# Means of the latents first in TensorE's step, and one routing block in place of two spread over three steps

## The chip, the cores and the metric

The kernel runs on one core of a Trainium2 chip (trn2). The metric is the device time of one execution in microseconds, taken as the median of several runs.

## What is computed

The input is x of 16 sequences (tiles) by 128 rows by 256 features, with a context of the same shape. Four blocks follow one another, each added to x through a gate. The change lies in the first and in the start of the second:

```
x = x + tanh(g_xattn[0]) * L0_xattn(layernorm(x), ctx)   # attention over 64 latents
x = x + tanh(g_ffn[0])   * L0_ffn(layernorm(x))          # 16 experts, top 2, and one shared expert
x = x + tanh(g_xattn[1]) * L1_xattn(layernorm(x), mask, ctx)
x = x + tanh(g_ffn[1])   * L1_ffn(layernorm(x))          # 16 experts, top 4, and a shared expert
```

In L0_xattn, of each tile:

```
theta_x = theta_w @ ctx + b;  phi_x, g_x = phi_w @ x + b, g_w @ x + b
p   = softmax(theta_x^T phi_x)
t_x = p @ g_x                                  # 64 latents x 256
h   = relu((t_x - mean(t_x)) * rsqrt(var(t_x) + eps) * gamma + beta)   # over all of the tile
out = out_w @ h + b + ctx
```

In L0_ffn the router takes the softmax of 16 logits of each row, picks the best two, and gives each row a place in the list of its experts; the shared expert is silu(x @ sWg) * (x @ sWu) @ sWd for all rows.

## The kernel before

The five engines run programs of their own, and the order of the work on each is written out by hand. The first attention is a loop of 26 steps (A_STEPS). In step i an engine goes through a list of pairs (lag, stage) and runs the stage on tile i - lag, if there is such a tile. The lags are LOAD 0, LATENTS 1, SCORES 2, TURN_P 3, WEIGH 4, MEAN 5, VAR 6, OUT 7, TURN_X 8, LOGITS 9 and RANK 10. So 11 tiles are in flight at once, and a tile passes from engine to engine by semaphores. Below, "step 12" is the step with i = 12.

What a tile meets, with the names of stages and the lines of the instructions in the profile:

- TensorE (PE): `latents` (L1552, L1554, behind two filler matmuls L1542), `scores` (L1570), `turn_g` (L1562), `turn_p` (L1580), `weigh` (L1592), `means` (L1608, two tiny matmuls that sum the latents' mean of one tile and the power of the tile before over the partitions), `lat_out` (L1619), then `turn_rows` (L1479) and `logits` (L1511, L1512) of the row-normalised result.
- VectorE (DVE): `maxes` (L1113), `sums` (L1120), `tx_stats` and `tx_aggregate` (L1124, L1130), then five small operations on the result of `means`: `tx_mean` (L1134), `tx_var` (L1153), `tx_deviation` (L1138), `tx_centred` (L1158) and `tx_square` (L1146); `tx_scaled` (L1164); `lat_add` (L1170, adds the output of `lat_out` to x), the second layernorm of that tile (L926, L932, L938 `row_eps(1)`, L945 `normalise(1)`), and `split_rows` (L956).
- ScalarE (ACT): `exps` (L731), `latents_out` (L711), `tx_out` (L751), `relu` (L756), `split_rows` (L673) and others.
- GpSimd (POOL): two powers with exponent -0.5, `row_rstd` (L579) and `lat_rstd` (L585), `add_context` (L593, L596), and the scatters of finished rows to their experts' lists (L608).

`logits` of four tiles (a block) share a PSUM bank with `means`, so `logits` first waits until DVE has read the results of `means` (`logits_bank_free`). When a block's fourth tile has its logits, DVE works out the routing in ten parts, r0[0] to r0[9] (L1004 to L1067), PE counts the ranks (`rank`, L1528) in the bank of `weigh`, and DVE turns them into places (`router_place`, L1092 to L1098). There are four blocks. Behind the loop PE runs the shared expert in four steps of 512 rows: `shared_gate_up` (12 matmuls, L1457 to L1459), `shared_down`; DVE's part is `shared_hidden` (L1242), the table of the experts' lists (`count_tiles`, `fill_table`, `take_table`), `shared_low`, `shared_add` (L1261). Then SP loads the experts' rows (L460), and PE turns them (L1733).

## Time and profile before

| What | Value |
|---|---|
| Median of 3 runs | 744.26 us (741.51 to 748.68) |
| The profiled execution | 744.77 us, span 743.0 us |
| Mean granted clock of TensorE | 0.88 of 2.4 GHz |
| PE busy | 563.8 us (76%) |
| DVE busy | 491.7 us (66%) |
| ACT busy | 309.7 us (42%) |
| POOL busy | 310.8 us (42%) |
| Chain that ended last | PE 50%, DVE 26%, issue 6%, DMA 6%, ACT 5%, POOL 3% of the span |

The profiled execution is one run of the program, 1.77 us longer than its span (what lies around it). The shares of busy time are means over the whole span; the first attention and the start of the shared expert, which the change touches, take the first 182 us of it. The three runs lie within 1% of each other.

### The profile page before, as it was taken

The numbers are of one execution on the slowest core, as the hardware profiler recorded it, in microseconds if no ns is written. First come the engines' busy times: TensorE is split into PE (matmuls) and PEld (weight loads), VectorE is DVE, ScalarE is ACT, GpSimd is POOL, SyncE is SP. The second block draws the span as 40 slices with busy tenths as digits, with TensorE's granted clock in tenths as the row PEclk, the third lists the DMA queues.
The fourth block names the chain that finished last, engine by engine and source line by source line (L and its number), as shares of the span: only waits on it lengthen the run. The fifth ranks groups of instructions, "written<-read, shape, count | busy, mean of one in ns | idle before, by whom it ended". The sixth has DMA issues, their size and how long they took to land.

```text
span 743.0 us, 13250 instructions
## 1 busy us (share of the span) xinstructions
PE 563.8 (76%) x3440; PEld 490.9 (66%) x3440; DVE 491.7 (66%) x1663; ACT 309.7 (42%) x720; POOL 310.8 (42%) x384
## 2 busy tenths in 40 slices
PE   3777897667878851689763799999599999999700
PEld 2545674456778750478652578888499999999600
DVE  4599886847545427977676788767455656555358
ACT  2677764122445430254421445444245454545300
POOL 3335345572355564531345787300024545454500
PEclk9899996569999985699975789999699999999955
DMA  7435301122564425400013356422234444444277
GB/s 248 168 129 180 118 1 45 51 103 82 163 197 146 146 100 201 157 1 2 30 58 112 128 168 221 132 64 68 60 90 135 131 132 129 131 131 133 78 305 274
DMA packets 57782, 91.97 MB, mean 124 GB/s; under 512 B 9328, under 2 KB 39984, under 8 KB 57712
## 3 DMA queue, kind: packets, MB, share of 16 engines
q1 hardware_dynamic: 46960, 61.35, 26.6%
q0 software_dynamic: 10752, 29.77, 10.5%
q8 instruction: 34, 0.56, 0.3%
q14 instruction: 36, 0.29, 0.1%
HBM read 54.90 MB, written 36.18 MB: 123 GB/s over the span
## 4 chain that ended last, share of the span: by engine, by line
PE 50%; DVE 26%; issue 6%; DMA 6%; ACT 5%; POOL 3%; SPq 2%; DVEq 0%; ACTq 0%; POOLq 0%
DVE x L1351 5%; PE pair_bank L1457 5%; PE gu_bank L1457 5%; PE gu_bank L1458 5%; PE gu_bank L1459 5%; PE pair_bank L1458 4%; PE pair_bank L1459 4%; PE bank L1733 3%; PE bank L1457 3%; PE bank L1458 3%; PE bank L1459 3%; DMA xs<-x_rows 2%; POOL rstd L579 2%; DVE bn L926 2%; DVE xn L945 2%
## 5 line engine op out<-in xcount | busy, mean ns | idle before, releaser
L631 POOL DMA_INDIRECT y_rows<-ysb,dst x128 | 122.8, 959 | 218.4 <-ACT ysb L803 194.9
L608 POOL DMA_INDIRECT x_rows<-xn,xidx x96 | 101.8, 1060 | 27.5 <-issue 27.2
L579 POOL TENSOR_TENSOR rstd<-ve,mhalf 128x1 f32<-128x1 f32 x64 | 34.9, 552 | 141.7 <-DVE ve L938 141.6
L1304 DVE TENSOR_TENSOR sT_lo<-bank,sT_hi 128x512 fp32r<-128x512 f32 (+1 forms) x64 | 37.9, 592 | 80.9 <-ACT sT_hi L810 80.7
L1457 PE MATMUL gu_bank<-w,sx_hi 128*128 x256 | 85.0, 332 | 2.6 <-DVE sx_lo L1287 1.7
L1458 PE MATMUL gu_bank<-w,sx_hi 128*128 x256 | 79.3, 310 | 0.0
L1459 PE MATMUL gu_bank<-w,sx_lo 128*128 x256 | 79.3, 310 | 0.0
L803 ACT ACTIVATE ysb<-pair_bank 128x512 f32<-128x512 f32 x64 | 38.2, 598 | 64.0 <-PE pair_bank L1788 37.0
L796 ACT ACTIVATE sgs<-gu_bank 128x352 f32<-128x352 f32 (+1 forms) x64 | 27.8, 434 | 71.7 <-PE gu_bank L1459 70.8
L1351 DVE SCALAR_TENSOR_TENSOR x<-yg,wj,x 128x256 f32<-128x256 f32 x96 | 42.1, 512 | 22.8 <-DMA yg<-y_rows 22.8
L1457 PE MATMUL pair_bank<-w,sT_hi 128*128 x128 | 41.3, 323 | 13.8 <-issue 8.0
L1457 PEld LDWEIGHTS gu_bank<-w,sx_hi 128*128 128x128 f32 x256 | 49.0, 192 | 3.9 <-issue 3.9
L1458 PEld LDWEIGHTS gu_bank<-w,sx_hi 128*128 128x128 f32 x256 | 49.2, 192 | 0.0
L1459 PEld LDWEIGHTS gu_bank<-w,sx_lo 128*128 128x128 f32 x256 | 49.0, 191 | 0.0
L1287 DVE TENSOR_TENSOR sx_lo<-bank,sx_hi 128x512 fp32r<-128x512 f32 x64 | 43.8, 684 | 5.1 <-ACT sx_hi L789 5.1
L1733 PE MATMUL bank<-ident,xs 128*128 128x128 f32 x256 | 39.8, 281 | 9.6 <-issue 6.0
L789 ACT ACTIVATE sx_hi<-bank 128x512 fp32r<-128x512 f32 x64 | 38.6, 605 | 15.3 <-PE bank L1733 15.2
L945 DVE TENSOR_SCALAR xn<-x,mv,rstd 128x256 f32<-128x256 f32 x64 | 31.5, 497 | 15.4 <-POOL rstd L579 14.0
L772 ACT ACTIVATE sh_hi<-sh_h 128x512 fp32r<-128x512 f32 x28 | 17.7, 632 | 57.0 <-DVE sh_h L1242 57.0
L1457 PEld LDWEIGHTS pair_bank<-w,sT_hi 128*128 128x128 f32 x128 | 24.3, 190 | 23.4 <-issue 22.3
L1457 PE MATMUL bank<-xT_hi,shw 128*128 128x512 f32 x96 | 39.4, 410 | 0.0
L1458 PE MATMUL bank<-xT_hi,shw 128*128 128x512 f32 x96 | 38.7, 403 | 0.0
(278 smaller groups left out, 1721.4 us busy)
## 6 DMA issues: line engine op xcount, KB each, us to landing
xs<-x_rows SPq DMA_DIRECT2D x128, 132.0 KB
yg<-y_rows SPq DMA_DIRECT2D x24, 512.0 KB, 7.6
w_raw<-ffn_w SPq DMA_DIRECT2D x17, 384.0 KB, 3.6
raw<-ffn_w SPq DMA_DIRECT2D x22, 256.0 KB, 2.8
x_rows<-zeros SPq DMA_DIRECT2D x2, 2112.0 KB, 13.2
sh_raw<-ffn_w SPq DMA_DIRECT2D x6, 384.0 KB, 6.1
x<-x_in SPq DMA_DIRECT2D x4, 512.0 KB, 7.8
y_rows<-ysb,dst POOLq DMA_INDIRECT x128
```

The lines of the kernel that those rows point to most:

```text
L579: pool.tensor_tensor(rstd[:, b:b + 1], ve[:, b:b + 1], mhalf[:, 0:1], ALU.pow)\
L608: pool.indirect_dma_start(x_rows[n], bass.IndirectOffsetOnAxis(ap=xidx[n][:, b, j:j + 1], axis=0), xn[n][:, b, :], None).then_inc(sent_ok[ ...
L631: pool.indirect_dma_start(y_rows[n], bass.IndirectOffsetOnAxis(ap=dst[:, s:s + 1], axis=0), ysb[n][:, i % 2, j * D:j * D + D], None).then_ ...
L789: act.activation(sx_hi[n][:, i % 2, :], bank[i % 2], ACT.Copy).then_inc(spa["hi"], 1)
L803: act.activation(ysb[n][:, i % 2, :], bank[6 + i % 2], ACT.Copy).then_inc(spa["y_sb"], 1)
L945: dve.tensor_scalar(xn[n // 2][:, b, 0:D], x[:, b, :], mv[:, b, 0:1], rstd[:, b:b + 1], ALU.subtract, ALU.mult).then_inc(norm[n]["xn"], 1)
L1287: dve.tensor_tensor(sx_lo[n][:, i % 2, :], bank[i % 2], sx_hi[n][:, i % 2, :].bitcast(F32), ALU.subtract).then_inc(spa["lo"], 1)
L1351: ins = dve.scalar_tensor_tensor(x[:, b, :], y, wj[n][:, b, j:j + 1], x[:, b, :], ALU.mult, ALU.add)
L1457: pe.matmul(to, w[0], xv[0], start=start, stop=False)
L1458: pe.matmul(to, w[0], xv[1], start=False, stop=False)
L1459: return pe.matmul(to, w[1], xv[0], start=False, stop=stop)
L1733: last = pe.transpose(bank[i % 2][:, o:o + P], xs[n][:, g % 3, j, c * P:c * P + P], ident[:])
```

## The change

Three things are moved; no instruction is added or removed on any engine but for waits.

1. On PE, `means` and `last_means` stand behind `turn_g` and ahead of `latents`, where they stood behind `weigh`. On DVE the five operations on their result stand right behind `maxes`, ahead of `lat_add`, where they stood behind `sums` and `row_eps(1)`; `tx_var` is ahead of `tx_mean`. On POOL `lat_rstd` is ahead of `row_rstd(1)`.
2. The routing of block 1 was spread as that of block 0 is: parts 0 to 4 in step 17, parts 5 to 9 in step 18, rank and places in step 19. Now only block 0 is; block 1 has all of them in step 17. The scatters of its rows may start in step 18 instead of 20.
3. The first `shared_gate_up` is cut in two. Its gate half stands in step 22, behind the last `lat_out`, and needs only the first four normalised tiles; its up half stands in step 24, behind the last `logits`, and ahead of the last `rank`.

```
@@ rank_lag @@
-            return RANK + 2 if blk < 2 else RANK
+            return RANK + 2 if blk < 1 else RANK
@@ POOL @@
-                for lag, stage in ((OUT, row_rstd(1)), (VAR, lat_rstd), (LOAD, two(row_rstd(0))),
+                for lag, stage in ((VAR, lat_rstd), (OUT, row_rstd(1)), (LOAD, two(row_rstd(0))),
...
@@ DVE, first_attention @@
-                        (LOGITS + 1, r0[2]),
+                        (VAR, tx_var), (MEAN, tx_mean), (LOGITS + 1, r0[2]), (MEAN, tx_deviation), (VAR, tx_centred),
+                        (MEAN, tx_square),
...
-                        (RANK + 2, of_blocks((0, 1), router_place(0))), (RANK, of_blocks((2, 3), router_place(0)))):
+                        (RANK + 2, of_blocks((0,), router_place(0))), (RANK, of_blocks((1, 2, 3), router_place(0)))):
@@ PE @@
-                    pe.wait_ge(norm[1]["lo"], NB)
+                    pe.wait_ge(norm[1]["lo"], PER if k == 0 else NB)
...
+            def first_up(b):
+                if b == NB - 1:
+                    shared_up(0, 0)
...
-                for lag, stage in ((SCORES, scores), (SCORES, turn_g), (LATENTS, latents), (OUT, lat_out),
-                                   (WEIGH, weigh), (MEAN, means), (MEAN + 1, last_means)):
+                for lag, stage in ((SCORES, scores), (SCORES, turn_g), (MEAN, means), (MEAN + 1, last_means),
+                                   (LATENTS, latents), (OUT, lat_out), (WEIGH, weigh)):
                     if 0 <= i - lag < NB:
                         stage(i - lag)
+                if i == NB + OUT - 1:
+                    shared_gate(0, 0)
                 for lag, stage in ((TURN_X, turn_rows(1, A_ROWS)), (LOGITS, logits(0, logits_bank_free)),
-                                   (TURN_P, turn_p), (RANK + 2, of_blocks((0, 1), rank(0, rank_bank_free))),
-                                   (RANK, of_blocks((2, 3), rank(0, rank_bank_free)))):
+                                   (TURN_P, turn_p), (LOGITS, first_up), (RANK + 2, of_blocks((0,), rank(0, rank_bank_free))),
+                                   (RANK, of_blocks((1, 2, 3), rank(0, rank_bank_free)))):
                     if 0 <= i - lag < NB:
                         stage(i - lag)
-            shared_gate_up(0, 0)
             table_count(0)
             shared_gate_up(0, 1)
```

DVE's instructions in step 12, before (nmx is the maximum, x the tile to which `lat_add` adds, lat_col and txmv_all the small columns of the latents' mean and power):

```order
L1113 TENSOR_REDUCE nmx<-pair_bank 128x2
L1170 SCALAR_TENSOR_TENSOR x<-bank,tg,x 128x256
L926 BN_STATS bn<-x 128x6
L932 BN_AGGR mv<-bn 128x2
L1120 RECIPROCAL rr<-rs 128x2
L938 TENSOR_SCALAR ve<-mv 128x1
L1134 COPY lat_col<-bank 64x1
L1153 TENSOR_SCALAR lat_col<-bank 64x1
L1138 TENSOR_TENSOR lat_col<-txmv_all,lat_col 64x1
L1158 SCALAR_TENSOR_TENSOR hu_all<-tx_78,lat_col,lnorm 64x256
L1146 SCALAR_TENSOR_TENSOR txmv_all<-lat_col,txmv_all 64x1
L1124 BN_STATS tx<-tx_76 64x6
```

and now:

```order
L1113 TENSOR_REDUCE nmx<-pair_bank 128x2
L1153 TENSOR_SCALAR lat_col<-bank 64x1
L1134 COPY lat_col<-bank 64x1
L1138 TENSOR_TENSOR lat_col<-txmv_all,lat_col 64x1
L1158 SCALAR_TENSOR_TENSOR hu_all<-tx_78,lat_col,lnorm 64x256
L1146 SCALAR_TENSOR_TENSOR txmv_all<-lat_col,txmv_all 64x1
L1170 SCALAR_TENSOR_TENSOR x<-bank,tg,x 128x256
L926 BN_STATS bn<-x 128x6
L932 BN_AGGR mv<-bn 128x2
L1120 RECIPROCAL rr<-rs 128x2
L938 TENSOR_SCALAR ve<-mv 128x1
L1124 BN_STATS tx<-tx_76 64x6
```

The five operations on the latents' columns have moved from behind `row_eps(1)` (L938) to ahead of `lat_add` (L1170); both places lie between `maxes` and `tx_stats`.

PE in a step of the same kind, before, from `turn_p` of one step to `means` of the next:

```order
L1580 MATMUL pair_bank<-ident,p_sb_73 128x128 x4
L1570 MATMUL pair_bank<-thph_70 128x256 x2
L1562 MATMUL gu_bank<-ident,thph_70 128x128 x2
L1542 MATMUL bank<-w_50 128x512 x2
L1552 MATMUL bank<-ctx_b,lw 128x256
L1554 MATMUL bank<-xn_54,lw 128x256
L1619 MATMUL bank<-hu_all,low 128x256
L1592 MATMUL gu_bank<-pT_sb_75,g_all 128x256 x2
L1608 MATMUL bank<-txmv_all,ones 64x2
```

and now:

```order
L1580 MATMUL pair_bank<-ident,p_sb_73 128x128 x4
L1570 MATMUL pair_bank<-thph_70 128x256 x2
L1562 MATMUL gu_bank<-ident,thph_70 128x128 x2
L1608 MATMUL bank<-txmv_all,ones 64x2
L1542 MATMUL bank<-w_50 128x512 x2
L1552 MATMUL bank<-ctx_b,lw 128x256
L1554 MATMUL bank<-xn_54,lw 128x256
L1619 MATMUL bank<-hu_all,low 128x256
L1592 MATMUL gu_bank<-pT_sb_75,g_all 128x256 x2
```

`means` has moved from the end of this stretch to the middle of it, ahead of everything that waits for `relu`.

PE at the last `logits` (step 24) and the last `rank` (step 25), as a piece of the difference; w_50 holds the shared expert's weights:

```order
 L1511 MATMUL bank<-rw,xT_hi_51 128x36
 L1512 MATMUL bank<-rw,xT_lo_53 128x18
+L1457 MATMUL gu_bank<-xT_hi_51,w_50 128x512
+L1458 MATMUL gu_bank<-xT_lo_53,w_50 128x512
+L1459 MATMUL gu_bank<-xT_hi_51,w_50 128x512
+L1457 MATMUL gu_bank<-xT_hi_51,w_50 128x512
+L1458 MATMUL gu_bank<-xT_lo_53,w_50 128x512
+L1459 MATMUL gu_bank<-xT_hi_51,w_50 128x512
 L1528 MATMUL gu_bank<-sel,tri 128x64
 L1530 MATMUL gu_bank<-cnt,ones_b 128x16 x4
```

The six matmuls of the first up half stand in the gap ahead of the last `rank`; the six of the gate half stand in the same way ahead of `turn_rows` of step 22.

## Rows read from the trace of the kernel before

**Rows 1.** Stages: busy PE, PEld, DVE, ACT, POOL; granted clock, DMA share, GB/s.

```profile
44.00:112.00 68.00, 57.27 (x311) 43.93 (x312) 62.14 (x225) 48.96 (x145) 29.58 (x46) 1.00 0.34 105
112.00:147.00 35.00, 22.35 (x92) 15.44 (x92) 26.05 (x133) 10.70 (x29) 20.04 (x25) 0.64 0.12 45
147.00:162.00 15.00, 8.64 (x36) 7.24 (x35) 7.32 (x40) 2.90 (x5) 11.67 (x13) 0.50 0.29 105
```

**Rows 2.** Waits, 66 to 148 us: who for whom, total, times, longest.

```profile
DVE x L1170 <- PE bank L1619: 8.6, 10, 1.8
...
PE bank L1511 <- DVE lat_col L1153: 5.7, 9, 1.7
```

**Rows 3.** Timeline of step 12: start, length, instruction, idle before.

```profile
83.52 0.48 DVE L1170 SCALAR_TENSOR_TENSOR x<-bank,tg,x 128x256 f32<-128x256 f32 x1 [0.72 <-PE bank L1619]
...
84.78 0.14 DVE L1134 COPY lat_col<-bank 64x1 f32<-64x1 f32 x1
84.80 0.48 ACT L751 ACTIVATE tx<-gu_bank,lb 64x256 f32<-64x256 f32 x1
...
85.09 0.26 PE L1511 MATMUL bank<-rw,xT_hi 128*128 128x36 f32 x1 [0.17 <-DVE lat_col L1153]
...
85.59 0.41 DVE L1124 BATCH_NORM_STATS2 tx<-tx 64x6 f32<-64x256 f32 x1
...
86.72 1.03 DVE L1164 SCALAR_TENSOR_TENSOR hu_all<-hu_all,lat_col,lnorm 64x256 f32<-64x256 f32 x1
86.74 0.73 POOL L596 TENSOR_TENSOR x<-x,ctx_b 128x256 f32<-128x256 f32 x1
```

**Rows 4.** Timeline, step 16 and the first lat_out of step 17.

```profile
110.32 0.55 POOL L579 TENSOR_TENSOR rstd<-ve,mhalf 128x1 f32<-128x1 f32 x1 [3.32 <-DVE ve L938]
...
110.83 0.54 POOL L585 TENSOR_TENSOR lat_col<-lat_col,mhalf 64x1 f32<-64x1 f32 x1
...
113.03 0.38 ACT L673 ACTIVATE xT_hi<-bank 128x256 fp32r<-128x256 f32 x1 [2.09 <-POOL x L596]
...
115.81 1.22 PE L1619 MATMUL bank<-hu_all,low 128*128 128x256 f32 x2 [3.17 <-ACT hu_all L756]
```

**Rows 5.** Timeline, steps 18 and 19: DVE and ACT.

```profile
123.14 0.48 DVE L1170 SCALAR_TENSOR_TENSOR x<-bank,tg,x 128x256 f32<-128x256 f32 x1 [1.76 <-PE bank L1619]
...
124.85 0.47 ACT L751 ACTIVATE tx<-gu_bank,lb 64x256 f32<-64x256 f32 x1 [2.54 <-PE gu_bank L1592]
...
127.63 0.46 DVE L1164 SCALAR_TENSOR_TENSOR hu_all<-hu_all,lat_col,lnorm 64x256 f32<-64x256 f32 x1
...
129.85 0.48 DVE L1170 SCALAR_TENSOR_TENSOR x<-bank,tg,x 128x256 f32<-128x256 f32 x1 [1.76 <-PE bank L1619]
...
133.70 0.46 DVE L1164 SCALAR_TENSOR_TENSOR hu_all<-hu_all,lat_col,lnorm 64x256 f32<-64x256 f32 x1
```

**Rows 6.** Timeline, steps 22 to 25, and the first shared matmul behind them.

```profile
150.36 0.66 PE L1479 MATMUL bank<-ident,xn 128*128 128x128 f32 x2 [1.89 <-DVE xT_lo L956]
...
156.22 0.17 DVE L1028 CAST tif<-ti 128x8 f32<-128x8 uint32 x1
...
157.18 0.24 PE L1528 MATMUL gu_bank<-sel,tri 128*128 128x64 bf16 x1 [4.20 <-DVE sel L1048]
...
157.45 0.78 PE L1457 MATMUL bank<-xT_hi,w 128*128 128x512 f32 x1
...
157.66 0.17 DVE L1067 TENSOR_TENSOR wj<-top,wrec 128x8 f32<-128x8 f32 x1
```

**Rows 7.** Timeline behind the last step, to the first pair of experts' rows.

```profile
162.90 0.69 DVE L1242 TENSOR_TENSOR sh_h<-sh_h,gu_bank 128x512 f32<-128x512 f32 x1 [4.29 <-PE gu_bank L1459]
...
165.98 0.69 DVE L1242 TENSOR_TENSOR sh_h<-sh_h,gu_bank 128x512 f32<-128x512 f32 x1 [1.01 <-PE gu_bank L1459]
...
176.18 3.00 SPq L460 DMA_DIRECT2D xs<-x_rows  x6
...
181.70 1.07 PE L1733 MATMUL bank<-ident,xs 128*128 128x128 f32 x8
```

19 lines of the change are left out of this document (13 added, 6 removed).

## The prediction

> **What bounds the kernel now.** I read the view by stages first. From 44 to 112 us DVE is busy for 62.1 of 68 us and PE for 57.3, at full clock; from 112 to 147 DVE falls to 26.1 of 35, PE to 22.4, and the clock is 0.64 of full speed; from 147 to 162 everything is half idle at 0.50 [rows 1]. So the loop is bound by DVE, then by hand-overs between engines, and behind it by a serial chain. No more than 5.9 us of idle DVE can be taken out of the first stage, however well the order is set.
>
> Next the view of waits, because it names the hand-overs. DVE waited 8.6 us in ten steps for `lat_out` ahead of `lat_add`, and PE 5.7 us in nine steps for `tx_var` ahead of `logits` [rows 2]. These are two halves of one loop: `lat_add`, the latents' columns, `logits`, `turn_p`, `scores`, `latents`, `lat_out`, `lat_add`. The other loop is `lat_add` to `tx_scaled` on DVE, `relu` on ACT, `lat_out` on PE, `lat_add`.
>
> Last the timeline, one step of each kind. In step 12 the five operations on the columns take DVE from 84.78 to 85.59, 0.81 us, while it had stood idle 0.72 us ahead of `lat_add` [rows 3]. That is the piece that the change moves into the gap.
>
> **The change part by part.** All terms are against the profiled execution of 744.77 us; minus is a gain.
>
> Plain steps 10 to 12. PE is the bound there: the rows of one step follow each other with little between. After the move `logits` no longer waits, which is 0.17 us in step 12 [rows 3]; the nine waits come to 5.7 [rows 2], so I take up to 0.3 for each of the other two, less than their mean, since these are the tight steps. `tx_stats` can't come forward by the whole 0.81: ACT's `tx_out` ends at 84.80 + 0.48 = 85.28 against a start of 85.59, so 0.31 at most, and PE gives less. I take the waits: -0.6 with 0.17 + 0.17 + 0.3. Ends: 0, if PE only waits at `lat_out` instead, and -2.2, three gaps of 0.72.
>
> Steps 7 to 9, in which DVE has no gap. Its work is the same, so nothing is won, and something is exposed: `normalise(1)` needs `row_rstd`, which takes 0.55 on POOL [rows 4], and the columns (0.81) and `tx_stats` (0.41) used to cover it. Now `tx_stats` alone does. 0.55 and some 0.1 for two hand-overs, less 0.41, leaves 0.2 a step, so +0.6 for three. Ends 0 and 3 x 0.65 = +2.
>
> Steps 13 to 16. Step 13 is full on DVE, so 0. In steps 14 and 15 DVE idled before `lat_add` and PE before `logits`; both go, until PE's own work binds: -0.4 at the start of step 16, and -0.2 for step 16 itself. Ends 0 and -1.6, twice the piece.
>
> The order on POOL. In step 16 the second power stands between the first and `add_context` (110.83, 0.54 us), ACT's `split_rows` waits for `add_context` until 113.03, and PE's `lat_out` for all of it, 3.17 us [rows 4]. With `lat_rstd` ahead of `row_rstd`, and its input early, the 0.54 leaves this chain: -0.5. In other steps it delays nothing, since POOL waits there for DVE (3.32 us ahead of the first power) [rows 4].
>
> Here a rule of the Trainium skill bears on the POOL order. In step 12 `tx_scaled` took 1.03 us where it takes 0.46 elsewhere, and POOL's addition started beside it, at 86.74 for 0.73 [rows 3, 5]. The page "SBUF — State Buffer", section "Who interferes with whom", says that such a DVE instruction and a GpSimd one share a pair of ports under an exclusive lock, and the second to issue waits for the whole of the first. By this rule the earlier POOL work may hit `normalise` or `tx_stats` in place of `tx_scaled`; as the trace has it, one of them is hit in each step either way, so I leave the sum as it is. If the meeting went away in every step from 12 to 15, it would be four times 0.57, -2.3 by the same rows.
>
> The routing of block 1. Parts 5 to 9 back to back take 156.22 to 157.83, 1.6 us [rows 6]. They leave step 18 and enter step 17. In step 17 DVE's stretch from `lat_add` to `tx_scaled` grows by 1.6 and shrinks by the 0.81: +0.8. In step 18 that stretch is 127.63 - 123.14 = 4.49 us, in step 19 133.70 - 129.85 = 3.85 [rows 5]. Neither can fall below what ACT allows: `tx_out` ends 2.2 us behind `lat_add` (124.85 + 0.47), then come `tx_stats`, `normalise` and `split_rows`, about 1.2, which makes 3.4. So -1.1 and -0.45. The gap of 1.76 us ahead of `lat_add` [rows 5] takes the columns and also the places of block 1. Sum -0.75; ends +0.8 (only the growth) and -2.4 (0.81 in each of three steps). PE's `rank` of block 1 now waits in step 17 for DVE's part 7; queued behind it are `means` and `lat_out`, which wait for the end of DVE's step anyway, and `turn_p`, `scores` and `latents` of that step are ahead of it: 0.
>
> The scatters of block 1 go out two steps sooner, so two of the 32, at some 1.3 us each, leave the end of POOL's row. In step 19 they lengthen POOL's row by two scatters, but the next power has a gap of this size. SP's first load of rows at 176.18 [rows 7] waits for the table too, which DVE finishes in the chain below: 0.
>
> Steps 20 to 22. There is no `tx_stats` to come forward, and `normalise` waits for POOL, so the columns were cover and are gap filler now: 0.
>
> The split `shared_gate_up`. Its first matmul started at 157.45 and DVE got the result at 162.90 after an idle time of 4.29 us, the next at 165.98 [rows 6, 7]. The clock is half [rows 1]: six matmuls of 0.43 us are 2.6 us. The up half lies in the 4.20 us in which PE waits for part 7 [rows 6]: cost 0. The gate half lies ahead of `turn_rows` of tile 14, and behind that come ACT's and DVE's split and `turn_rows` of tile 15, which started at 150.36, 1.89 us after PE fell idle [rows 6]. 2.6 us of matmuls in front of that chain push it by 2.6, less its slack: the 1.89 us of idle time, of which the splits of tile 14 still need some 0.5. So about +1.25. Both halves gone from the end, the second pair starts as soon as the last places are read, about 158.0 + 1.25, and takes 12 x 0.43 = 5.15 at half clock, which is 164.4; before it was done at 165.9. DVE's chain (`shared_hidden` at 165.98, table, `shared_add`), which leads to the last `shared_down` and to the first turn at 181.70 [rows 7], moves by the same: -1.5. Ends: 0, and -3.9, when the second pair finds the full clock (12 x 0.23 = 2.8).
>
> Sum: -0.6 + 0.6 - 0.6 - 0.5 - 0.75 - 1.5 = -3.35, and 744.77 - 3.35 = 741.4. Behind 182 us nothing is changed. I say 741.2, as the median of the runs lies 0.5 below the profiled one and the sum is made against the latter.
>
> **The rivals.**
>
> *The gaps only move.* DVE is at 62.1 of 68 us [rows 1], and the piece taken from behind `lat_add` is still between `maxes` and `tx_stats`. If every plain step is bound by ACT's chain from `maxes` to `tx_out`, the loop wins nothing, and the tail's -1.5 has the +0.6 of steps 7 to 9 against it: 743.9. For it: `tx_stats` is only 0.31 behind its input [rows 3]. Against it: the 1.76 us gaps of steps 18 and 19 [rows 5] have no such neighbour.
>
> *The clock helps.* The granted clock is half from about 115 us on, most of the time, and PE was idle for 3.17 us just before it fell [rows 1, 4]. A shorter wait there may keep it up for steps 17 to 19; `lat_out` took 1.22 us at half clock [rows 4], some 0.5 more than at full, and that is 1.5 us in three steps. The new gate and up halves may raise it ahead of the second pair, which is the -3.9 in place of -1.5. Both: 741.4 - 1.5 - 2.4 = 737.5, and with all of DVE's early gaps 735. The page "TensorE: Matmul & The Clock Gate", section "Part 1: The HAM clock gate", of the Trainium skill says that hardware sets the clock to half or to full by how busy the array has been; by that rule the idle time ahead of `lat_out` decides, and the trace agrees as far as the 3.17 us go.
>
> *Slower: the clock falls earlier.* PE no longer stops at `logits`, it stops in one piece at `lat_out`, where it waits for `relu`. If in a router step (13 or 14) this joined wait grows as long as the 3.17 us of step 17, the clock falls at 90 us in place of 115. PE is busy 57.3 of 68 us at full clock there [rows 1]; at half clock each step's matmuls no longer fit its 6 us, and each step costs at least 0.5 us more at `lat_out` and, by twice the matmuls, some 0.8 more at `weigh`, an estimate from the former. For four to six steps that is +5 to +8, less the 3.35: 748 with the middle. [...]
>
> **How the numbers follow.** The forecast (739 to 742.9) has 0.50, the moving gaps (743 to 745.5) 0.18, the helping clock (734.5 to 738.9) 0.22, the falling clock (746 to 751) 0.10. The range leaves out half of the last case and the far end of the third, which the three runs before (741.51 to 748.68) show a median can reach by chance as well: 734 to 748. A measurement of this kernel can tell a difference from none at about 1%, 7.4 us. Below 736.8 (744.26 less 7.4) lies most of the helping clock, whose middle is 737, and the low edge of the forecast's ends: 0.19. Above 751.7 lies only the far end of the falling clock: 0.05. Within 1%: 0.76.
>
> **What would show it.** `logits` no longer waits for `lat_col`, and the 1.76 us ahead of `lat_add` in steps 18 and 19 fall to about 1. `lat_out` of tile 15 comes about 1.9 us sooner; the last `turn_rows` comes 0.7 sooner only; the first turned rows of experts (181.70) come 3.4 sooner, and all behind them is shifted by that. DVE's first `shared_hidden` no longer waits 4.29 us. I am wrong if the clock's low stretch changes its length by more than a few us, if steps 7 to 9 lose more than 0.3 us each, or if anything behind the first turn changes its length.

## The result and the profile after

The changed kernel takes 739.28 us (median of nine runs), the kernel before 747.52 in runs beside it: a ratio of 0.99, interval 0.985 to 0.9949. Timed once more on another chip it was 738.66 against 744.86, ratio 0.9929 (0.9897 to 0.9961). So it is faster by 0.7 to 1.0%, and both intervals leave out 1.00. By the medians it is 8.2 and 6.2 us, where the forecast had 3.1. One of the nine runs, 797.43 us at a mean clock of 0.71, was in a slow state and is left out of the ratio.

The profiled execution of the changed kernel shows less: 744.14 us against 744.77, a span of 742.3 against 743.0. The two spans agree, but the first experts' rows are turned at 175.30 us in place of 181.70 [rows 7]. So 6.4 us were won in the touched part and 5.7 us lost behind it. Both have to be explained.

First the stages of the changed kernel. The columns are those of [rows 1].

```profile
44.00:112.00 68.00, 57.38 (x312) 46.71 (x311) 62.11 (x226) 49.60 (x147) 31.83 (x48) 0.97 0.34 105
112.00:147.00 35.00, 22.04 (x100) 17.66 (x100) 27.44 (x138) 10.02 (x28) 22.70 (x28) 0.67 0.17 63
147.00:162.00 15.00, 12.75 (x56) 10.10 (x57) 9.43 (x51) 4.38 (x7) 11.64 (x12) 0.64 0.30 110
```

The first stage is as full as before: 62.11 us of DVE, 62.14 before. In the second and third stages more is done in the same time: DVE 27.44 and 9.43 us against 26.05 and 7.32 [rows 1].

The waits from 66 to 148 us answer to [rows 2].

```profile
DVE x L1170 <- PE bank L1619: 2.6, 5, 1.0
...
DVE xn L945 <- POOL rstd L579: 1.9, 4, 0.7
DVE tx L1124 <- ACT tx L751: 1.8, 6, 0.9
...
PE bank L1608 <- DVE z L990: 6.6, 3, 2.7
PE bank L1619 <- ACT hu_all L756: 5.4, 6, 1.7
PE bank L1608 <- DVE txmv_all L1130: 4.7, 7, 1.3
```

`lat_add` waited 8.6 us for `lat_out` and now waits 2.6; `logits` waited 5.7 us for `lat_col`, and that row is gone. In their place stand waits that were not there or were short: PE at `means` for `tx_aggregate` (4.7 us in seven steps), DVE at `tx_stats` for `tx_out` (1.8 us in six, 0.4 in two before) and DVE at `normalise` for the row's power on POOL (1.9 us in four). The largest new row is PE at `means` for `z` (L990), 6.6 us in three steps. `means` writes into the bank in which the logits of a block stand, and it waits in each router step until DVE has read them. Before, PE waited in that window also for `relu`:

```profile
PE bank L1619 <- ACT hu_all L756: 11.0, 7, 3.2
```

With the 5.7 for `lat_col` that was 16.7 us. Now 6.6, 5.4 and 4.7 make 16.7 again, so these waits of PE changed their place and not their sum; DVE's wait ahead of `lat_add` is what became shorter.

The timeline shows where they lie, in step 10, in which DVE has no gap, and in step 12, which answers to [rows 3].

```profile
69.10 0.42 DVE L1124 BATCH_NORM_STATS2 tx<-tx 64x6 f32<-64x256 f32 x1 [0.20 <-ACT tx L751]
...
70.46 0.25 PE L1608 MATMUL bank<-txmv_all,ones 128*64 128x2 f32 x2 [0.49 <-DVE txmv_all L1130]
...
72.07 0.60 PE L1619 MATMUL bank<-hu_all,low 128*128 128x256 f32 x2
...
83.79 0.48 DVE L1170 SCALAR_TENSOR_TENSOR x<-bank,tg,x 128x256 f32<-128x256 f32 x1
84.82 0.47 ACT L751 ACTIVATE tx<-gu_bank,lb 64x256 f32<-64x256 f32 x1
85.33 0.42 DVE L1124 BATCH_NORM_STATS2 tx<-tx 64x6 f32<-64x256 f32 x1 [0.18 <-ACT tx L751]
85.77 0.56 POOL L593 TENSOR_SCALAR ctx_b<-ctx_b,lob,tg 128x256 f32<-128x256 f32 x1
85.81 0.66 DVE L945 TENSOR_SCALAR xn<-x,mv,rstd 128x256 f32<-128x256 f32 x1
...
86.78 0.62 DVE L1164 SCALAR_TENSOR_TENSOR hu_all<-hu_all,lat_col,lnorm 64x256 f32<-64x256 f32 x1
```

In step 10 `means` starts 0.49 us after PE fell idle, and `latents` and `lat_out` follow back to back behind it, so `lat_out` (72.07) is bound by PE's new order and no longer by `relu`. In step 12 the gap of 0.72 us ahead of `lat_add` is gone, and `tx_stats` comes at once when `tx_out` ends.

Steps 16 and 17 answer to [rows 4].

```profile
111.09 0.38 ACT L673 ACTIVATE xT_hi<-bank 128x256 fp32r<-128x256 f32 x1 [1.90 <-POOL x L596]
...
112.98 0.25 PE L1608 MATMUL bank<-txmv_all,ones 128*64 128x2 f32 x2 [2.63 <-DVE z L990]
...
113.86 1.22 PE L1619 MATMUL bank<-hu_all,low 128*128 128x256 f32 x2 [0.63 <-ACT hu_all L756]
```

The wait of 3.17 us ahead of `lat_out` is now 2.63 ahead of `means`, for `z`, and 0.63 ahead of `lat_out`: the wait was split, not removed, and `lat_out` takes 1.22 us, its length at half clock, as before.

Steps 18 to 20 answer to [rows 5].

```profile
121.72 0.48 DVE L1170 SCALAR_TENSOR_TENSOR x<-bank,tg,x 128x256 f32<-128x256 f32 x1
...
123.42 0.47 ACT L751 ACTIVATE tx<-gu_bank,lb 64x256 f32<-64x256 f32 x1 [2.54 <-PE gu_bank L1592]
...
123.92 0.42 DVE L1124 BATCH_NORM_STATS2 tx<-tx 64x6 f32<-64x256 f32 x1 [0.86 <-ACT tx L751]
...
124.98 0.47 DVE L1164 SCALAR_TENSOR_TENSOR hu_all<-hu_all,lat_col,lnorm 64x256 f32<-64x256 f32 x1
...
126.69 0.48 DVE L1170 SCALAR_TENSOR_TENSOR x<-bank,tg,x 128x256 f32<-128x256 f32 x1 [0.40 <-PE bank L1619]
```

From `lat_add` to `tx_scaled` it is 3.26 us now (121.72 to 124.98), against 4.49 and 3.85 before. The gaps of 1.76 us ahead of `lat_add` are 0 and 0.40.

The end of the stage answers to [rows 6] and [rows 7].

```profile
147.32 0.66 PE L1479 MATMUL bank<-ident,xn 128*128 128x128 f32 x2 [0.37 <-DVE xT_lo L956]
...
154.09 0.24 PE L1528 MATMUL gu_bank<-sel,tri 128*128 128x64 bf16 x1 [1.40 <-DVE sel L1048]
...
155.36 0.68 DVE L1242 TENSOR_TENSOR sh_h<-sh_h,gu_bank 128x512 f32<-128x512 f32 x1
...
159.38 0.69 DVE L1242 TENSOR_TENSOR sh_h<-sh_h,gu_bank 128x512 f32<-128x512 f32 x1 [1.96 <-PE gu_bank L1459]
...
169.73 3.00 SPq L460 DMA_DIRECT2D xs<-x_rows  x6
...
175.30 1.94 PE L1748 MATMUL bank<-ident,xs 128*128 128x128 f32 x8
```

The first `shared_hidden` no longer waits, and the second waits 1.96 us for the second pair.

### The profile page after: what moved, and what is told of

Read it like the earlier page. It is cut to its first block, busy times and chain, and to the rows that moved or that the text cites. A ratio compares the mean times of both kernels' runs of the same rounds, so it can differ in the third digit from the quotient of the medians.

```text
span 742.3 us, 13250 instructions
## 1 busy us (share of the span) xinstructions
PE 568.0 (77%) x3440; PEld 500.3 (67%) x3440; DVE 491.4 (66%) x1663; ACT 310.2 (42%) x720; POOL 309.6 (42%) x384
## 4 chain that ended last, share of the span: by engine, by line
PE 49%; DVE 25%; issue 9%; DMA 7%; POOL 5%; ACT 5%; SPq 1%; DVEq 0%; POOLq 0%; ACTq 0%
DVE x L1351 5%; PE pair_bank L1457 5%; PE gu_bank L1457 5%; PE gu_bank L1459 4%; PE gu_bank L1458 4%; PE pair_bank L1458 4%; PE pair_bank L1459 4%; PE bank L1457 3%; PE bank L1748 3%; PE bank L1458 3%; PE bank L1459 3%; POOL rstd L579 3%; DMA y_rows<-ysb,dst 3%; DVE w L1106 2%; DMA xs<-x_rows 2%
## 5 line engine op out<-in xcount | busy, mean ns | idle before, releaser
L579 POOL TENSOR_TENSOR rstd<-ve,mhalf 128x1 f32<-128x1 f32 x64 | 34.9, 554 | 125.7 <-DVE ve L938 125.5
L1457 PE MATMUL bank<-xT_hi,shw 128*128 128x512 f32 x96 | 40.1, 418 | 0.0
L1458 PE MATMUL bank<-xT_hi,shw 128*128 128x512 f32 x96 | 39.6, 412 | 0.0
```

What stands on the lines that cost most here:

```text
L579: pool.tensor_tensor(rstd[:, b:b + 1], ve[:, b:b + 1], mhalf[:, 0:1], ALU.pow)\
L1457: pe.matmul(to, w[0], xv[0], start=start, stop=False)
L1458: pe.matmul(to, w[0], xv[1], start=False, stop=False)
```

## How the runs are read

Twelve more executions were profiled. The start of the first `lat_out` moves by up to 1.4 us between runs (49.76 to 51.14), also between two runs of one kernel (50.88 and 50.17 for the kernel before). Behind it the steps of one kernel repeat themselves to 0.02 us as long as the granted clock is the same. So everything is counted from `lat_out` to `lat_out`; that of tile k lies in step k + 7, and "step 8" is the time from `lat_out` of tile 0 to that of tile 1. In the first three expectations below, the `lat_out` at 115.81 is called that of tile 15 and the one at 146.17 that of tile 22; they are those of tiles 10 and 15, in steps 17 and 22.

The columns of the table: the length of steps 8, 9 to 11, 12 and 13, 14 to 16, 17, 18, 19 and 20, 21 and 22; from the last `lat_out` to the first turned experts' rows; the sum from tile 0 to there; from there to the end of the span.

| Kernel | 8 | 9-11 | 12-13 | 14-16 | 17 | 18 | 19-20 | 21-22 | tail | sum | rest |
|---|---|---|---|---|---|---|---|---|---|---|---|
| before | 7.53 | 18.93 | 11.96 | 18.96 | 7.55 | 6.07 | 12.78 | 11.51 | 35.53 | 130.8 | 561.3 |
| before, again | 7.53 | 18.93 | 11.97 | 18.96 | 7.55 | 6.06 | 12.43 | 12.00 | 36.80 | 132.2 | 560.2 |
| after | 7.08 | 19.75 | 11.71 | 17.06 | 7.12 | 6.60 | 10.00 | 11.63 | 33.21 | 124.2 | 567.0 |
| after, again | 8.42 | 18.92 | 11.71 | 17.06 | 7.13 | 6.61 | 10.31 | 11.13 | 30.75 | 122.0 | 564.1 |
| means alone | 7.57 | 19.77 | 11.71 | 17.06 | 7.13 | 5.99 | 9.58 | 11.44 | 36.76 | 127.0 | 561.0 |
| routing alone | 7.53 | 18.94 | 11.96 | 18.97 | 7.54 | 6.74 | 11.16 | 11.99 | 35.00 | 129.8 | 564.7 |
| split alone | 7.53 | 18.93 | 11.96 | 18.97 | 7.54 | 6.00 | 11.85 | 12.00 | 33.33 | 128.1 | 561.0 |
| after, DVE's columns back | 7.65 | 19.79 | 13.10 | 19.33 | 7.47 | 6.75 | 11.65 | 12.96 | 32.96 | 131.7 | 563.0 |
| after, routing back | 9.23 | 18.78 | 11.71 | 17.07 | 7.11 | 6.00 | 9.51 | 11.43 | 33.32 | 124.2 | 560.8 |
| after, POOL's order back | 8.66 | 19.91 | 11.40 | 16.82 | 7.56 | 6.60 | 9.97 | 11.50 | 33.29 | 125.7 | 560.9 |
| after, gate half later | 9.23 | 18.71 | 11.71 | 17.05 | 7.13 | 6.61 | 9.68 | 11.48 | 32.99 | 124.6 | 560.5 |
| routing back, fillers | 7.32 | 19.76 | 11.72 | 17.04 | 7.15 | 6.00 | 9.65 | 12.87 | 32.85 | 124.4 | 560.5 |
| routing back, gate half early | 6.52 | 19.76 | 11.71 | 17.06 | 7.11 | 6.00 | 10.54 | 11.36 | 33.27 | 123.3 | 559.9 |
| the same, POOL's order back | 8.43 | 19.56 | 11.39 | 16.79 | 7.58 | 5.96 | 10.55 | 11.11 | 31.11 | 122.5 | 559.1 |

## The experiments

**The first part alone.** TensorE's means, DVE's columns and POOL's order, and nothing of the rest:

```diff
-((SCORES, scores), (SCORES, turn_g), (LATENTS, latents), (OUT, lat_out), (WEIGH, weigh), (MEAN, means), ...
+((SCORES, scores), (SCORES, turn_g), (MEAN, means), (MEAN + 1, last_means), (LATENTS, latents), (OUT, lat_out), ...
```

> Only the first part of the change: TensorE's means and VectorE's columns early, and lat_rstd ahead of the second row_rstd on GpSimd. Block 1 is still routed over two steps and shared_gate_up stays whole. Measured by the start of the first turn_rows of the experts (181.70 us before, 175.30 with the whole change, so -6.4). My theory (the parts add up): this part brings what the two traces show up to lat_out of tile 15, about -1.95, and the 0.8 of columns taken out of steps 17 to 19, about -0.8; so the first turn comes at 178.9 (between 178.3 and 179.7), and lat_out of tile 15 at about 113.9 against 115.81. Steps 8 to 11 still lose some 0.8 of it. Rival A (only together): alone it brings less than 1 us at the first turn, as the gain of steps 17 to 19 needs a clock that the other parts raise. Rival B (gaps only move): lat_out of tile 15 within 0.5 of 115.81. Total time by mine 0.99 to 1.00 of before; 0.99 or less would mean that the attention stages behind it gain as well.

Measured: 740.32 us against 743.92, ratio 0.9964 (0.9932 to 0.9997); `lat_out` of step 17 at 113.47, where 113.9 was expected, the last one 90.25 us behind the first in place of 95.29, the first turn at 177.24, sooner than the 178.3 to 179.7 expected. The part brings 5.0 us in the loop, and rivals A and B both fall: it wins 5.6 us in steps 14 to 20 and 0.25 in 12 and 13, and loses 0.8 in 9 to 11. Its step 20 took 4.51 us at full clock, and further down such a step takes 5.5 at half clock. So up to 1.0 of the 5.0 us may be the clock's.

**The second part alone.** The routing of block 1 in one step:

```diff
-            return RANK + 2 if blk < 2 else RANK
+            return RANK + 2 if blk < 1 else RANK
```

> Only the second part: the routing of block 1 in one step in place of two. My theory: nothing changes up to step 16 (lat_out of tile 15 within 0.3 of 115.81), then step 17 grows by 1.6 (its columns are still behind lat_add), and steps 18 and 19 shrink by at most 1.1 and 0.45; so alone it costs 0 to +0.5 at the first turn of the experts (181.70), and pays only with the first part. Rival A (adds up by itself): it brings the -1.2 to -1.6 that the two traces show for steps 18 and 19, and the first turn comes at 180.3. Rival B (the two scatters that leave the end of GpSimd's row are the gain): the first turn comes 1 us or more sooner although the loop is not shorter. Total time 0.997 to 1.003 of before by mine.

Measured: 746.02 us against 743.92, ratio 1.0036 (1.0007 to 1.0065); the first turn at 180.12. The expected cost at the first turn did not come; rival A's 180.3 was near. But the loop does not bear rival A out. Alone the part makes step 18 longer by 0.67 (6.74 for 6.07) and steps 19 and 20 shorter by 1.3 to 1.6 than in the two profiles of the kernel before, with step 20 at a clock of 0.97 in place of 0.74 and 0.50. At the last `lat_out` that is 94.83 for 95.29. The run with the split alone, whose loop is that of the kernel before, stands at 94.78. So a gain in the loop from this part alone is not shown. The whole run is slower, and the rest behind the first turn is 564.7 us in this profile.

**The third part alone.** `shared_gate_up` split, the halves in steps 22 and 24:

```diff
+                if i == NB + OUT - 1:
+                    shared_gate(0, 0)
...
-            shared_gate_up(0, 0)
```

> Only the third part: the gate half of the first pair ahead of turn_rows in step 22, the up half behind logits in step 24. My theory: the loop is the same up to lat_out of tile 22 (146.17 us before, within 0.4), the last turn_rows comes 1.0 later (151.4 against 150.36), the first shared_hidden 3 to 4 sooner than 162.90 and the second at 163 to 164 in place of 165.98; the first turn comes at 179.4 to 180.2 against 181.70 (-1.5 to -2.3). Rival A (clock): the added matmuls at 147 to 158 us raise the granted clock before the second pair, and the first turn comes at 178 or sooner. Rival B (needs the other parts): the late turn_rows costs as much as the end gains, and the first turn stays within 0.5 of 181.70. Total time 0.995 to 1.000 of before.

Measured: 743.31 us against 743.92, ratio 0.9972 (0.9939 to 1.0005). The last `lat_out` came at 144.72, 94.78 us behind the first in place of 95.29 and 95.43, though nothing ahead of it was moved: that much the loop scatters in steps 18 to 22. The tail is 33.33 us against 35.53 and 36.80, so the part brings 2.2 to 3.5. The last `turn_rows` is 5.10 us behind the last `lat_out` in place of 4.19, the expected late start; the first `shared_hidden` came at 157.18, 12.46 us behind the last `lat_out` in place of 16.73.

**The kernel before, once more.**

> The kernel before, once more, as a measure of chance. Both theories: ratio 1.00 with an interval that holds it. What it tells apart is where the scatter sits: if the first turn of the experts comes within 0.3 us of 181.70 again and the total differs by more than 1 us, then the runs differ in the attention stages behind it (by the stretches of low granted clock there), and a total says little about a few us in the loop; if the first turn itself moves by 1 us or more, one profile of a kernel can't carry terms of 0.5 us.

Measured: 744.13 against 743.92, ratio 1.0005 (0.9975 to 1.0035). The first turn came at 182.40 although its first `lat_out` was 0.7 sooner: 1.3 us of chance in the tail alone, where the clock stood at 0.62 in the 4 us behind 180. So a term of 0.5 us can be read from the steps of the loop, and can't from the tail. The intervals of the three parts hold 1.00 or end within 0.1% of it; only the table tells them apart.

**The whole change without its routing.**

```diff
-            return RANK + 2 if blk < 1 else RANK
+            return RANK + 2 if blk < 2 else RANK
```

> The whole change, but the routing of block 1 over two steps again, as before. Measured by lat_out of tiles 10 to 15 and by the first turn_rows of the experts, each against lat_out of tile 0 of the same run, as the start of the loop lies up to 0.9 us apart between runs. With the whole change: tile 10 62.72, tile 15 90.95, first turn 124.16 behind tile 0; with the first part alone 63.24, 90.25, 127.01. My theory now (the routing in one step costs on top of the first part, as its 1.6 us no longer lie in a gap): tile 15 at 90.3 to 90.6 behind tile 0 and the first turn at 123.3 to 123.7, so the kernel is 0.4 to 1.2 us shorter than with the whole change. The theory of the prediction (the places of block 1 fill the gaps of steps 18 and 19): tile 15 1.0 to 1.6 later than with the whole change, at 92.0 to 92.5. Rival (clock alone): the steps of tiles 11 to 13 differ from those of the whole change by the time of lat_out and of latents at half clock and nothing else. Total within 0.3 per cent of the whole change in either case.

Measured: 738.41 against 744.86, ratio 0.9917 (0.9888 to 0.9946); tile 15 at 90.84, first turn 124.16 behind tile 0. By the sum this is no shorter, but step 8 is 1.7 us longer here (9.23 for 7.53), in a stretch of low clock that is not the routing's, as the run with the gate half later has the same 9.23 with it. Tile 15 lies near the expected 90.3 to 90.6 and far from the 92.0 to 92.5 of the prediction's theory. Steps 18 to 20 take 15.51 us against 16.60 with the whole change. The nearest match is the run with the gate half later, which has the new routing and the same clock in these steps (0.74, 0.66 and 1.00 against 0.72, 0.66 and 1.00): 16.29 against 15.51, so the new routing costs 0.8 us. The places of block 1 do not fill a gap once the columns are gone from behind `lat_add`: step 18 is 6.60 us in every kernel with the whole first part and the new routing, and 6.00 without the latter. Of the whole kernel 0.9917 and 0.9929 can't be told apart.

**Only TensorE's order.** DVE's five operations back behind the second statistics:

```diff
-                        (VAR, tx_var), (MEAN, tx_mean), (LOGITS + 1, r0[2]), (MEAN, tx_deviation), (VAR, tx_centred),
-                        (MEAN, tx_square),
+                        (LOGITS + 1, r0[2]),
...
+                        (MEAN, tx_mean), (VAR, tx_var), (MEAN, tx_deviation), ... (VAR, tx_centred), (MEAN, tx_square),
```

> The whole change, but VectorE's five operations on the columns back behind the second statistics; only TensorE's order and GpSimd's are new. It asks which half of the move makes the steps of tiles 7 to 9 (steps 14 to 16) 1.9 us shorter in sum (18.96 before, 17.06 with the change). My theory: it needs both, since TensorE's means give VectorE nothing while its columns stand behind lat_add; steps 14 to 16 stay within 0.4 of 18.96, and steps 10 and 11, which the change made 0.7 longer (11.92 before, 12.61 after), are back within 0.2 of 11.92. Rival A (TensorE's order alone): logits no longer waits behind means, and steps 14 to 16 take 17.1 to 17.6. Rival B (the clock falls early as in four of the six kernels with means first): the granted clock is under 1.00 between 40 and 68 us again although VectorE's order is the old one, which would put it on TensorE's order. Total 0.995 to 1.000 of before by mine.

Measured: 745.36 against 744.58, ratio 1.0027 (0.9999 to 1.0055). Its waits from 66 to 148 us, total, times, longest:

```profile
DVE x L1170 <- PE bank L1619: 9.5, 10, 1.8
...
PE bank L1511 <- DVE lat_col L1153: 10.1, 11, 2.2
```

Both hand-overs are worse than before (8.6 and 5.7 [rows 2]). Steps 14 to 16 take 19.33 us, steps 12 and 13 13.10: 1.5 us more than before, where the change has 0.25 and 1.90 less. So the gain comes with the five columns' place on DVE, and TensorE's order without it costs. (DVE's part alone wasn't tried; that with `means` late the columns would stand early only to wait is argued, not shown.) The granted clock stayed full from 40 to 68 us, so rival B fell.

Steps 9 to 11 take 19.79 us with DVE's old order and 19.77 with the new, but the equal sums have different causes. With the old order steps 10 and 11 took 12.77 us, where 11.92 was expected, and in step 10 the wait stands at `logits` and not at `means`:

```profile
67.43 0.26 PE L1511 MATMUL bank<-rw,xT_hi 128*128 128x36 f32 x1 [1.06 <-DVE lat_col L1153]
...
69.54 0.28 PE L1608 MATMUL bank<-txmv_all,ones 128*64 128x2 f32 x2
```

So this run doesn't show what the changed kernel loses its 0.8 us to. The reading that it is `means` ahead of `latents` and `lat_out` rests on the timeline of step 10 above, with its 0.49 us ahead of `means` and `lat_out` back to back behind it.

**POOL's order undone.**

```diff
-((VAR, lat_rstd), (OUT, row_rstd(1)), (LOAD, two(row_rstd(0))),
+((OUT, row_rstd(1)), (VAR, lat_rstd), (LOAD, two(row_rstd(0))),
```

> The whole change, but on GpSimd row_rstd(1) ahead of lat_rstd again. My theory: steps 8 to 15 are the same, step 17's lat_out (tile 10) comes 0.4 to 0.55 later, as the second power stands between the first and add_context again: 63.1 to 63.3 us behind lat_out of tile 0 in place of 62.72. Rival A: in steps 7 to 11, in which normalise waits for the row's power, the old order has that power 0.55 sooner and these steps come out 0.2 to 0.3 shorter each (tile 4 at 25.7 to 26.3 behind tile 0 in place of 26.8), which more than pays for step 17. Rival B: no difference anywhere, as the latents' power has its input early enough to be done before the row's input comes. Total within 0.3 per cent in each.

Measured: 739.78 against 744.86, ratio 0.9921 (0.9894 to 0.9948). Step 17 is 0.44 us longer, as expected. Steps 12 to 16 are 0.55 us shorter (28.22 for 28.77), which was not. From tile 5 to tile 10 the old order takes 30.59 us and the new one 30.70.

**The gate half behind `logits` of step 22**, in place of ahead of `turn_rows`:

```diff
-                if i == NB + OUT - 1:
-                    shared_gate(0, 0)
...
-(TURN_P, turn_p), (LOGITS, first_up), ...
+(TURN_P, turn_p), (LOGITS, first_gate), (LOGITS, first_up), ...
```

> The whole change, but the gate half of the first pair behind logits of step 22, in place of ahead of turn_rows. My theory: the last turn_rows no longer waits for it and comes about 1 us sooner (5.23 us behind lat_out of tile 15 with the whole change, 4.19 before, so 4.2 to 4.4 here); the gate half lies in the gap that follows; the first shared_hidden and the first turn come 0.8 to 1.1 sooner than with the whole change (33.2 us behind lat_out of tile 15, so 32.1 to 32.5). Rival A: the gate half is then late enough to stand ahead of logits of step 23, and the last places come as late as with the whole change: 33.2 again. Rival B (clock): the matmuls right behind lat_out kept the clock up, and without them the end of the loop stays at half clock longer; the first turn comes 34 us or more behind lat_out of tile 15.

Measured: 737.89 against 744.86, ratio 0.9896 (0.9847 to 0.9944). The last `turn_rows` came 4.86 us behind the last `lat_out`, and the tail is 32.99: 0.2 of the expected 0.8 to 1.1. That fits rival A.

**The changed kernel, once more.**

> The changed kernel once more, on the same chip as the others. Its first profile had the first turn of the experts at 175.30 (-6.4) and its end at 742.3 (-0.7), so 5.7 us were given back behind the touched stage, in which nothing is changed; the parts alone kept their gains (738.2 and 739.0). My theory: that was chance of the granted clock; in this profile the stretch from the first turn to the end is 558 to 564 us as in the other kernels (561.3, 560.2, 561.0, 564.7, 561.0), not 567.0, and the span is 734 to 739. Rival: an earlier end of the loop brings the second attention into a state in which the clock falls more often, and the stretch is 566 to 568 again. The median of the runs stands at 0.99 by either.

Measured: 738.66 against 744.86; span 736.3, first turn at 172.20, rest 564.1. The loop is the same to 0.02 us in steps 12 to 18. The rest is shorter than 567.0 but just outside the expected 558 to 564, and not within the 560 to 561 us of most kernels. Its tail is 2.5 us shorter than in the first profile, and the timeline of it shows why:

```profile
153.80 0.68 DVE L1242 TENSOR_TENSOR sh_h<-sh_h,gu_bank 128x512 f32<-128x512 f32 x1
156.48 0.69 DVE L1242 TENSOR_TENSOR sh_h<-sh_h,gu_bank 128x512 f32<-128x512 f32 x1 [0.61 <-PE gu_bank L1459]
```

2.68 us between the two in place of 4.02: the second pair ran at full clock (granted clock 0.85 from 144 to 158 us, 0.51 in the first profile).

**Fillers in the gaps.** The kernel without the routing, with matmuls that nobody reads at the end of TensorE's steps:

```diff
+                fill = {16: 8, 18: 2, 19: 3, 20: 12, 21: 8, 22: 6}.get(i, 0)
+                if fill:
+                    pe.wait_ge(a0["thph_sb"], 2 * NB)
+                    keep_streaming(bank[A_THPH], fill)
```

> The whole change without the new routing of block 1, and with matmuls whose result nobody reads put at the end of TensorE's steps (8 behind step 16, 2 behind 18, 3 behind 19, 12 behind 20, 8 behind 21, 6 behind 22), into gaps of 0.8 to 3.5 us. My theory (the granted clock falls behind TensorE's idle stretches, and half clock lengthens lat_out, latents and the pairs): the granted clock of 112 to 158 us rises from 0.65 to 0.85 or more, the steps of tiles 11 to 15 come 0.5 to 1.2 us shorter in sum (26.94 us from tile 10 to tile 15 without the fillers), and the first turn of the experts comes 31.0 to 32.0 us behind lat_out of tile 15 in place of 33.32; together 1.5 to 3.5 us. Rival A (fillers are in the way): means and lat_out wait for the fillers and the same stretch grows by 1 us or more. Rival B (not the clock): the clock rises, but nothing is shorter by more than 0.5, as VectorE and the hand-overs bound these steps.

The fillers behind step 22 write over the bank that holds the gate half's result, so this run changes part of the shared expert's sum; the instructions are the same. Measured: 737.13 against 744.58, ratio 0.9897 (0.9854 to 0.9941). Three windows of the kernel without fillers:

```profile
112.00:124.00 12.00, 9.15 (x38) 7.25 (x38) 10.69 (x61) 5.60 (x17) 6.45 (x9) 0.72 0.13 47
124.00:147.00 23.00, 12.44 (x70) 10.07 (x70) 17.09 (x79) 4.56 (x12) 15.32 (x19) 0.70 0.18 65
147.00:162.00 15.00, 13.05 (x56) 9.82 (x57) 9.87 (x56) 4.60 (x7) 11.34 (x13) 0.66 0.30 110
```

and with them:

```profile
112.00:124.00 12.00, 7.48 (x39) 5.97 (x37) 10.69 (x61) 5.73 (x17) 6.64 (x9) 0.86 0.13 47
124.00:147.00 23.00, 18.52 (x96) 14.37 (x95) 16.73 (x79) 4.17 (x11) 14.09 (x18) 0.85 0.17 60
147.00:162.00 15.00, 11.44 (x61) 8.96 (x60) 9.72 (x52) 4.47 (x8) 11.49 (x12) 0.89 0.29 104
```

The clock rose from 0.72, 0.70 and 0.66 to 0.86, 0.85 and 0.89, and the steps didn't follow: steps 18 to 21 take 21.45 us, 21.31 without fillers. (Step by step the clock rose from 0.72 to full in step 18 and from 0.64 to full in step 21, and these took 5.99 and 5.81 us without fillers, 6.00 and 5.81 with them. In step 19 it was 0.66 and in step 20 full in both runs, so the price of half clock in step 20 is shown further down, by another pair.) Step 22 grew from 5.63 to 7.07, because the eight fillers behind step 21 stood ahead of `lat_out`:

```profile
139.41 3.19 PE L1542 MATMUL bank<-w 128*128 128x512 f32 x7
142.40 1.05 PE L1619 MATMUL bank<-hu_all,low 128*128 128x256 f32 x2
```

So rival A holds in step 22 and rival B in steps 18 to 21; the tail won 0.5. Fillers bring nothing that these runs can show.

**The gate half in step 20**, into TensorE's idle 3.5 us and no longer in step 22, and the old routing:

```diff
+                if i == NB + WEIGH:
+                    shared_gate(0, 0)
             table_count(0)
```

> The whole change without the new routing of block 1 (as the earlier run without it), and with the gate half of the first pair at the end of TensorE's step 20 in place of inside step 22. There TensorE is idle for 3.52 us until the last means. My theory: the six matmuls (2.6 us at half clock) fit into that gap and cost nothing, and the last turn_rows comes 4.2 us behind lat_out of tile 15 again, in place of 5.10; the last places, the up half, the second pair and the first turn come 0.3 to 1.0 sooner than 33.32 us behind lat_out of tile 15, so 32.3 to 33.0; tile 15 stays 26.9 behind tile 10. Rival A: what ends last before the second pair is not turn_rows but VectorE's chain to the places, and the first turn stays at 33.2 to 33.5. Rival B (clock): the matmuls in the gap bring the granted clock of the last stage up, and the second pair runs at full clock: 31.5 us or less. Total 0.987 to 0.993 of before.

Measured: 736.63 against 745.41, ratio 0.9902 (0.9871 to 0.9934), sum 123.3 us. The last `turn_rows` is back at 4.19 us behind the last `lat_out`, and the gate half costs nothing. Tile 15 came 27.90 us behind tile 10, not 26.9, as step 20 ran at half clock (5.49 us). The tail is 33.27, near rival A, but the clock fell to 0.66 at 172 to 176 us, so the two can't be told apart by this run.

**The same with POOL's old order.**

```diff
-((VAR, lat_rstd), (OUT, row_rstd(1)), (LOAD, two(row_rstd(0))),
+((OUT, row_rstd(1)), (VAR, lat_rstd), (LOAD, two(row_rstd(0))),
```

> The run with the early gate half, and on GpSimd row_rstd(1) ahead of lat_rstd as before the change. In the earlier run that undid this order alone, step 17 came 0.44 us longer, steps 13 and 14 came 0.56 shorter, and steps 8 to 12, in which the granted clock fell for a moment at 64 to 68 us, can't be compared. What is open is whether the order helps at all. My theory: from tile 5 to tile 10 30.6 us again in place of 30.7, so the order is worth nothing there, and steps 10 and 11 (12.61 us with it) come 0.1 to 0.3 shorter as the row's power is no longer behind the latents'; the two runs come out within 0.5 us at tile 10. Rival: the early steps get longer without it (tile 5 at 33 us or more behind tile 0 against 32.0 to 32.5 where the clock doesn't fall), and the order is what keeps the steps of the changed kernel from losing more. Total within 0.3 per cent of the run with the early gate half alone.

Measured: 737.06 against 745.41, ratio 0.9899 (0.9865 to 0.9933). From tile 2 to tile 10 it takes 48.66 us, with the new order 48.50: steps 10 and 11 lose 0.28 where I had expected a gain, step 17 loses 0.47, steps 13 and 14 win 0.56. The order is worth 0.2 us in sum. The rival can't be judged: tile 5 came 33.17 us behind tile 0, as it said, but the clock fell twice between 42 and 60 us in this run. None of the variants with the whole first part can be told from the changed kernel by its time: the intervals of all ratios from 0.9896 to 0.9929 overlap.

## Why the prediction was right, and where it was off

The sign and the range were right; the size of the sum was half of what the stage gained, or a third. That the median of 739.28 lies so near the 741.2 forecast is in part luck. The touched stage gained more than was forecast, both profiles gave a part back behind it, and the kernel before took 747.52 us in the runs beside, not 744.26. The second median, 738.66, lies in the band of the helping clock. The prediction's -3.35 stands against -6.7 from tile 0 to the first turn in the first profile (130.82 to 124.16) and -10.2 in the second pair (132.23 to 122.04), whose difference is nearly all in the tails.

| Step of the prediction | Predicted | Measured (the first four rows at equal clock, the others not) |
|---|---|---|
| Steps 7 to 9, no gap | +0.6 | +0.04 in step 8 (means alone), +0.13 in step 9 |
| Plain steps 10 to 12 | -0.6 | +0.34: +0.47, +0.22, -0.35 |
| Steps 13 to 16 | -0.6 | -1.80: +0.10, -0.67, -0.76, -0.47 |
| POOL's order | -0.5 | -0.43 in step 17; over steps 10 to 17 -0.2 |
| Routing and steps 17 to 19 (`lat_out` of 18 to 20) | -0.75 | -2.25 in the first pair of profiles, -1.6 in the second |
| Steps 20 to 22 (`lat_out` of 21 and 22) | 0 | +0.1 and -0.9 |
| Split of `shared_gate_up` | -1.5 | -2.3 in the first pair of profiles, -6.0 in the second |
| Everything behind the first turn | 0 | +5.7 in the first pair of profiles, +3.9 in the second |

*The signs.* `logits` no longer waits, and the first `shared_hidden` doesn't either. The gaps of 1.76 us fell to 0 and 0.40, not to about 1. `lat_out` of tile 15 came 4.1 us sooner (1.9 said), the last `turn_rows` 3.0 (0.7), the first turn 6.4 (3.4). Two of the three marks of being wrong are there. What lies behind the first turn changed its length. So did the low clock: the granted clock from 110 to 165 us was 0.63 and 0.60 in the two profiles before and 0.69 and 0.75 after.

*Plain steps.* The step that failed is "`logits` no longer waits ..., so I take the waits". `logits` did stop waiting. But PE's wait moved to `means`, which now stands ahead of `latents` and `lat_out` and waits for `tx_aggregate`, the last thing that DVE does for it. I had named `lat_out` as the place to which the wait could go, with 0 as the worst end; it went to `means`, and the three steps came out 0.34 longer.

*Steps 7 to 9.* A loss was right, its cause was not. I had `normalise` wait for POOL; that happened once in these steps (0.34 us at 55.65), and in steps 9 to 11 PE's wait stands ahead of `means` again (0.48 and 0.49 us at 63.73 and 70.46).

*Steps 13 to 16.* The mechanism was right and the term mis-sized by three. In step 15 `lat_add` started with no gap, where it had one of 0.88 us, and from `lat_add` to `tx_scaled` DVE took 3.41 us (96.33 to 99.74) for 4.72 (96.62 to 101.34). I had capped the gain at "until PE's own work binds" with -0.4. The rows of DVE, before and then after:

```profile
99.38 0.56 DVE L1146 SCALAR_TENSOR_TENSOR txmv_all<-lat_col,txmv_all 64x1 f32<-64x1 f32 x1
...
100.36 0.66 DVE L945 TENSOR_SCALAR xn<-x,mv,rstd 128x256 f32<-128x256 f32 x1
```

```profile
99.03 0.39 DVE L945 TENSOR_SCALAR xn<-x,mv,rstd 128x256 f32<-128x256 f32 x1
```

The five operations on the columns took 1.13 us of this stretch and not 0.81, since `tx_square` ran beside a POOL operation and took 0.56 us for its usual 0.20; they are gone from it. `normalise` took 0.66 before and 0.39 after. In step 12 the meeting moved, as I had it: `tx_scaled` fell from 1.03 to 0.62 us and `normalise` rose from 0.46 to 0.66, since it starts 0.04 us behind POOL's scaling of the context (85.77, 0.56 us) where it had started 0.07 ahead. The two don't cancel, though: it is 0.2 us less in a step. `tx_stats`, which I had named as well, kept its 0.41 to 0.42. The page "SBUF — State Buffer" of the Trainium skill, section "Who interferes with whom", has an exclusive lock for this, by which the second to issue waits for the whole of the first. The trace agrees that the second is the one drawn out; but `normalise` is drawn out by 0.27 us beside an operation of 0.56, which is not the whole of it.

*POOL's order.* The 0.43 of step 17 is there to the tenth, and the run with the old order confirms it. "In other steps it delays nothing" failed: it costs 0.3 us each in steps 13 and 14. There `normalise` takes 0.66 us, beside POOL's scaling of the context (L593), and 0.42 with the old order, in which the latents' power keeps that operation back by 0.5.

*Routing and steps 17 to 19.* Two errors of opposite sign. The stretch from `lat_add` to `tx_scaled` fell to 3.26 us, near the 3.4 that I had set as ACT's limit; but the columns alone brought more than I had given them. With step 20 at half clock and the old routing (the run with the early gate half) steps 18 to 20 take 16.54 us for 18.86 and 18.49 before: -2.0 to -2.3, at my far end of -2.4. And the routing of block 1 in one step brought nothing: it lengthens step 18 by 0.6 us and over steps 18 to 20 costs 0.8 us at equal clock, 0.4 to 1.1 over all pairs of runs, in a kernel whose columns are gone. That the columns had already filled the gaps that it was to fill fits the rows, with 0 and 0.40 us left ahead of `lat_add`. What it brings alone isn't shown, as its own run differs from the kernel before by no more than the clock in step 20 may.

*The tail.* The price of the gate half was right: the last `turn_rows` came 1.04 us later behind `lat_out` (+1.25 predicted), the first `shared_hidden` did not wait. "Less its slack" was right as well. The gain was mis-sized, -2.3 for -1.5, since the clock rose to full in the middle of the second pair at 158 us. With the pair wholly at full clock the tail is 30.75 us in the changed kernel and 31.11 with the early gate half and POOL's old order, against 35.53 that is -4.8 and -4.4: the far end of -3.9 was too near.

*The clock.* The rival "the clock helps" had 0.22 and was partly what happened. Step 20 takes 4.5 us at full clock and 5.5 at half. The rows of this are from the run without routing, at full clock:

```profile
124.70 0.70 PE L1619 MATMUL bank<-hu_all,low 128*128 128x256 f32 x2 [0.55 <-ACT hu_all L756]
...
126.35 0.47 ACT L751 ACTIVATE tx<-gu_bank,lb 64x256 f32<-64x256 f32 x1 [1.22 <-PE gu_bank L1592]
...
129.17 0.70 PE L1619 MATMUL bank<-hu_all,low 128*128 128x256 f32 x2 [0.81 <-ACT hu_all L756]
```

and from the one with the early gate half, at half clock:

```profile
124.11 1.22 PE L1619 MATMUL bank<-hu_all,low 128*128 128x256 f32 x2 [0.63 <-ACT hu_all L756]
...
127.07 0.47 ACT L751 ACTIVATE tx<-gu_bank,lb 64x256 f32<-64x256 f32 x1 [2.54 <-PE gu_bank L1592]
127.57 0.42 DVE L1124 BATCH_NORM_STATS2 tx<-tx 64x6 f32<-64x256 f32 x1 [0.85 <-ACT tx L751]
...
129.60 1.22 PE L1619 MATMUL bank<-hu_all,low 128*128 128x256 f32 x2 [0.71 <-ACT hu_all L756]
```

`tx_out` starts 2.96 us behind `lat_out` in place of 1.65, since `lat_out` and `weigh` stand in a row ahead of it, and DVE waits 0.85 for it. In the changed kernel's first profile step 20 took 4.51, at full clock, so up to 1.0 of the 2.25 us is from that. The other half of the rival did not come: the clock still fell at 113.4 us, behind the 2.63 us in which PE waited for `z`.

The rival "the clock falls earlier" was not empty either. Of the nine executions with the whole first part eight show a stretch of low clock between 40 and 68 us (not the means alone); of the five without it none does. Steps 8 to 11 take 27.34 us in the means alone and from 26.28 to 28.57 in the eight, so with such a stretch the loop came out 1.1 us shorter to 1.2 longer. I had put the fall into steps 13 and 14, behind a wait as long as the 3.17 us of step 17; the fall behind the first `lat_out`, or just ahead of it, stands at 48 to 49 us in three of the eight executions, at 56 in four (step 8) and at 64 in one. In the run without routing a gap of 1.91 us of PE, up to 53.72, went before it. The run with POOL's order back has the same gap of 1.91 us up to 54.07 and no fall behind it until 64.3, so the gap alone does not settle it.

*Behind the first turn.* "All behind them is shifted by that" failed in the first profile. The window from 320 to 380 us of the kernel before:

```profile
320.00:380.00 60.00, 48.92 (x323) 43.69 (x321) 42.80 (x197) 26.06 (x81) 14.93 (x21) 0.95 0.04 12
```

and of the changed one:

```profile
320.00:380.00 60.00, 51.02 (x308) 45.52 (x307) 40.38 (x185) 23.80 (x73) 12.33 (x17) 0.87 0.04 14
```

In the second attention the clock was lower, and DVE did 12 instructions less in the same 60 us. With DVE's instructions matched one by one from the first turn on, the changed kernel had lost 1.35 us by 304 us of the kernel before's time, 5.25 by 366 and 6.6 by 468. Nine of the twelve later executions have a rest of 559.1 to 561.3 us, so the gain of the first stage can reach the end; the spans of 732.0 to 739.0 us of the eight of them that hold a part of the change show it. What stays open is why the rest was 564.1 us and more in the routing alone and in both profiles of the changed kernel. The executions above 561.3 are four of the six with the new routing of block 1, and none of the eight without it. That may be chance or a trace of the new routing. The routing alone has the slower median of twelve runs (746.02 against 743.92), which speaks for it; on one chip the changed kernel (738.66) and the run without its routing (738.41) differ by 0.25 us, which speaks against it. It stays open.

## What to carry to other kernels

A wait that stands at the head of an in-order engine's step has everything behind it as its price. Ask not only whether the waiting instruction's own consumer gains, but which matmuls now queue behind it: here the order with `means` ahead of `lat_out` cost 0.8 us in the full steps and paid only because the same move let another engine close its gap. Two parts that each fill the same idle stretch must be costed together: the routing of block 1 cost 0.8 us once the columns had left those steps. And where one profile gives back what a stage gained, count from a fixed event to the next; the steps that repeat to 0.02 us show what the total can't.

## What the runs showed of the hardware

The loop between two changes of the granted clock repeats to 0.02 us on different chips, so much of the scatter of this kernel is where TensorE's clock falls: with the first part of the change step 20 is 4.5 or 5.5 us, and the tail of the changed kernel is 30.8 or 33.2. TensorE had been idle before the falls: for 1.9 us ahead of the one in step 8 of the run without routing, for 2.6 us ahead of the one in step 17 of the changed kernel. But the same 1.9 us stand in another run with no fall behind them for 10 us. The section "Part 1: The HAM clock gate" of the page "TensorE: Matmul & The Clock Gate" of the Trainium skill says that the hardware gives full clock to an array that has been kept busy; the fillers bear it out, with 18.52 us of PE for 12.44 and a clock of 0.85 for 0.70. That this bought no time was the surprise: steps 18 and 21 kept their lengths to 0.01 us when the clock rose from 0.72 and 0.64 to full, while step 20 is 1.0 us shorter at full clock. What the clock is worth is a matter of the single step, and of whether its `lat_out` or its pair is what the next engine waits for.
